# Half of w1 behind the router's weights and the first half of x, in the queue of loads

**Profiler page.** How to read it: one execution, slowest core, us unless ns; L and a number is a source line. 1 busy time by engine, 2 the same in 40 slices (tenths; PEclk the granted TensorE clock), 3 DMA queues, 4 the chain that set the end, 5 groups by cost and what they waited for, 6 DMA issues and landing times.

```text
span 300.0 us, 4801 instructions
## 1 busy us (share of the span) xinstructions
PE 288.5 (96%) x1415; PEld 239.8 (80%) x1415; DVE 175.3 (58%) x296; ACT 128.5 (43%) x218; POOL 85.1 (28%) x152
## 2 busy tenths in 40 slices
PE   8799999899699999999999999999999999999994
PEld 3598887688578888888888888888888888888893
DVE  4799999954937554543345535864386543452352
ACT  2698685633825324343234333634154342341132
POOL 0201081015490996310222201010475441220000
PEclk9899999999999999999999999999999999999999
DMA  6954232211144474334333244032665244400003
GB/s 166 403 220 153 83 104 73 78 54 46 48 159 154 126 238 160 91 115 140 105 124 120 74 138 140 1 109 84 163 198 215 74 140 138 142 0 0 3 35 140
DMA packets 22965, 35.64 MB, mean 119 GB/s; under 512 B 4068, under 2 KB 12388, under 8 KB 22948
## 3 DMA queue, kind: packets, MB, share of 16 engines
q1 hardware_dynamic: 21844, 35.09, 35.7%
q10 hardware_dynamic: 1104, 0.35, 0.5%
HBM read 32.29 MB, written 2.10 MB: 115 GB/s over the span
## 4 chain that ended last, share of the span: by engine, by line
PE 75%; DVE 14%; DMA 4%; SPq 4%; ACT 1%; issue 1%; DVEq 0%
PE ps L377 21%; PE ps L378 21%; PE ps L379 21%; DVE w1q L997 4%; PE ps L515 3%; DMA w_room<-w_dram 3%; DVE y_lo L897 3%; SPq L319 2%; PE ps L574 2%; PE ps L546 2%; PE ps L544 2%; DVE w1q L1010 2%; PE ps L488 1%; ACT w1q L697 1%; SPq L239 1%
## 5 line engine op out<-in xcount | busy, mean ns | idle before, releaser
L377 PE MATMUL ps<-y_hi,wgu_hi 128*128 128x512 f32 x176 | 68.8, 391 | 0.0
L378 PE MATMUL ps<-y_lo,wgu_hi 128*128 128x512 f32 x176 | 68.8, 391 | 0.0
L379 PE MATMUL ps<-y_hi,wgu_lo 128*128 128x512 f32 x176 | 68.5, 389 | 0.0
L1119 DVE TENSOR_TENSOR act<-silu_g,ps 128x512 f32<-128x512 f32 x22 | 15.1, 685 | 57.7 <-PE ps L515 57.7
L1279 POOL CAST ad<-adr 128x64 fp32r<-128x64 f32 (+1 forms) x22 | 8.6, 390 | 139.3 <-PE ps L379 122.0
L682 ACT ACTIVATE act_hi<-act 128x512 fp32r<-128x512 f32 x22 | 13.9, 632 | 63.7 <-DVE act L1119 63.7
L379 PEld LDWEIGHTS ps<-y_hi,wgu_lo 128*128 128x128 f32 x176 | 33.0, 188 | 7.1
L377 PEld LDWEIGHTS ps<-y_hi,wgu_hi 128*128 128x128 f32 x176 | 33.0, 188 | 6.2
L378 PEld LDWEIGHTS ps<-y_lo,wgu_hi 128*128 128x128 f32 x176 | 33.1, 188 | 5.9
L377 PE MATMUL ps<-act_hi,wd_hi 128*128 128x512 f32 x88 | 34.5, 392 | 0.0
L378 PE MATMUL ps<-act_lo,wd_hi 128*128 128x512 f32 x88 | 34.5, 392 | 0.0
(11 more groups left out here) (158 smaller groups left out, 523.2 us busy)
## 6 DMA issues: line engine op xcount, KB each, us to landing
wgu<-wgu_dram SPq DMA_DIRECT2D x22, 512.0 KB, 3.3
blr<-bgu_dram SPq DMA_DIRECT2D x88, 64.0 KB
wd<-wd_dram SPq DMA_DIRECT2D x22, 256.0 KB, 4.0
y<-x_dram SPq DMA_DIRECT2D x4, 512.0 KB, 8.2
out_dram<-y SPq DMA_DIRECT2D x7, 256.0 KB, 2.9
w<-w_dram SPq DMA_DIRECT2D x2, 512.0 KB, 8.1
w_room<-w_dram SPq DMA_DIRECT2D x2, 512.0 KB, 10.1
bdr<-bd_dram SPq DMA_DIRECT2D x8, 128.0 KB
```

Of the source, the lines that this page charges most:

```text
L377: nc.tensor.matmul(out, w_hi, r_hi, start=start, stop=False, skip_group_check=True)
L378: nc.tensor.matmul(out, w_hi, r_lo, start=False, stop=False, skip_group_check=True)
L379: return nc.tensor.matmul(out, w_lo, r_hi, start=False, stop=stop, skip_group_check=True)
L1119: TT(act[:, s], silu_g[:, s], ps[:, UP], ALU.mult).then_inc(v_act, 1)
```

**Old kernel.**

| | before |
|---|---|
| median of 3 runs | 302.15 us (301.02 to 302.94) |
| profiled execution, its own time | 302.08 us |
| its span in the trace | 300.0 us |
| TensorE busy | 288.5 us (96%) |
| TensorE weight loads busy | 239.8 us (80%) |
| VectorE busy | 175.3 us (58%) |
| ScalarE busy | 128.5 us (43%) |
| GpSimd busy | 85.1 us (28%) |
| mean granted clock of TensorE | 0.992 |
| chain that ended last, by engine | PE 75%, DVE 14%, DMA 4%, SyncE's queue 4% |

**Reference program.**

```python
def L0(x, language_ids, W, Wr, A, B):            # mixture of 8 rank-16 adapters
    logits = x @ Wr.T + 5.0 * one_hot(language_ids)
    gates = softmax over the top 2 of logits, zero elsewhere
    h = einsum('btd,erd->bter', x, A)
    return x @ W.T + 2.0 * einsum('bter,bte,eor->bto', h, gates, B)

def L1(x, weight, scale_log, codebook, lora_A, lora_B):   # quantised weight
    lora_delta = lora_B @ lora_A * 0.5
    scale = exp(scale_log)                        # one per row and group of 128
    normalized = (weight + lora_delta) / scale
    quantized = cb[searchsorted(thresholds, normalized)]  # 8 levels, from codebook
    return x @ (quantized * scale + lora_delta).T

x = x + L0(x, ...)
x = x + L1(x, ...)
x = x + L2(x, ...)    # gated MLP, 512 -> 1376 -> 512, with adapters
x = x + L3(x, ...)    # adapter of rank 16
```

**Change tried.** The load of the first half of w1 (512 KB), which was the second of SyncE's queue, is issued after `aw` (272 KB) and the first half of x (two loads of 512 KB). Nothing else is changed.

```diff
             sp.dma_start(lora1[:], t["lora1"].rearrange("r (u n) -> r u n", u=2)).then_inc(ld_l1, 16)
-            load_w1(0)
             sp.dma_start(aw[:], chunks(t["aw"])).then_inc(ld_aw, 16)
             load_x(0)
+            load_w1(0)
             load_x(1)
             for c in range(0, KC, 2):
                 sp.dma_start(w0[:, c:c + 2], w0v[:, c:c + 2]).then_inc(ld_w0[c // 2], 16)
```

**Outcome.** Run time went up by 0.85%.

The changed kernel took 304.20 us, the median of 7 runs (303.87 to 305.00), beside 301.62 us for the kernel before in 7 runs of the same kind (301.02 to 302.94). The ratio is 1.0085, with a 95% interval of 1.0060 to 1.0111: slower by about 2.6 us. The 302.15 us given for the kernel before is the median of the first 3 of its 7 runs. In the two profiled executions the span grew from 300.0 to 302.0 us.

What follows compares the result with a forecast made beforehand. TensorE was taken as the limit over the whole span, but VectorE as carrying the chain from 14.90 to 59.73 us. The sum was 302.15 + 2.2 = 304.3 us, within 302.8 to 306.2.

Steps and rivals of the forecast that it cites:

- The chain of waits between 14.9 and 59.7 us runs through VectorE, so what moves VectorE there moves the end.: From VectorE's wait for w0 (14.90 us) to w1's transposes (59.73 us): VectorE has hardly a gap, and TensorE waits for it.
- The first half of w1 lands where the first half of x did, near 11.1 us.: Load of w1: same bytes ahead of it, so VectorE's first sum on it moves from 7.46 to 11.1 us, by 3.6 us.
- Of the delay of 3.6 us, the wait of 1.36 us for w0 absorbs a part; 2.2 us remain.: VectorE before w0: 3.6 - 1.36 = 2.2 us are left, added to 302.15 us.
- The router starts 1.3 us earlier, perhaps loses its half clock, and nobody gains from it.: TensorE's router: starts at about 9.9 us instead of 11.15, perhaps without half clock at 13 to 14 us; off the chain.
- Layer 0 starts 0.8 us later, and TensorE's later wait for the transposes hides it.: TensorE at layer 0: starts about 0.8 us later, as w0's low parts move from 18.11 to 20.3 us; hidden later.
- TensorE will be idle for over 2 us before the transposes of w1, and may get the half clock there, at the price of 1.7 us.: TensorE at w1's transposes: half clock for 3.4 us after the idle time would add 1.7 us, giving 306.0 us.
- the slower outcome: Whole kernel: ends over 1% slower, 306.0 us, if TensorE gets the half clock at w1's transposes; chance of slower 0.23.

**Why the prediction was right, and where it was not.**

**The main cause of the slower kernel is VectorE's later start on w1.** The load now lies behind `aw` and the first half of x, VectorE works in program order, and its first sum on w1 (w1 + `lora_delta`) stands ahead of all it does on w0. With nothing changed but a wait that held this first sum back to 11.04 us, in the old order of loads, the kernel took 304.01 us; the changed kernel took 304.20, the kernel before 301.62 to 301.81.

The steps of the prediction, one by one:

- *The chain of waits between 14.9 and 59.7 us runs through VectorE, so what moves VectorE there moves the end.* Right. The first operation on w0 moved by 2.14 us, the transposes of w1 by 1.99, the end of the span by 2.0. With the load yet one place later, the first sum and the transposes both moved by 3.20 us.
- *The first half of w1 lands where the first half of x did, near 11.1 us.* Right: 11.05 us.
- *Of the delay of 3.6 us, the wait of 1.36 us for w0 absorbs a part; 2.2 us remain.* Right: 3.59 and 2.14 us. The time was forecast as 304.3 us and came out at 304.20. That it came so close is partly luck: the forecast started from 302.15 us, the median of 3 runs, and 7 runs put the kernel before at 301.62. The rise was forecast as 2.2 us and measured as 2.6.
- *The router starts 1.3 us earlier, perhaps loses its half clock, and nobody gains from it.* Right in kind. It started 1.70 us earlier, some 0.4 us more than the bytes alone explain, and the clock was full where it had been 0.50. VectorE needs the router's logits only behind the work it is late with, so none of this reached the end.
- *Layer 0 starts 0.8 us later, and TensorE's later wait for the transposes hides it.* Right: 21.07 us for 20.22, and it did not reach the end. It was hidden at VectorE's earlier results too, and not only at the transposes.
- *TensorE will be idle for over 2 us before the transposes of w1, and may get the half clock there, at the price of 1.7 us.* This step, which carried the slower outcome and not the forecast itself, failed. That wait was 0.95 us before and stayed at 0.97 us. The tile that TensorE works on ahead of it waits for VectorE too: it starts right behind VectorE's last low parts of its input, 3.96 us before the transposes in the kernel before and 3.97 us in the changed one, and so moves with them. The added idle time stood before layer 0 instead, 3.57 us of it, and the half clock followed there, from 21 to 24.4 us. The prediction had moved the router's start earlier and layer 0's start later, but had not added up the gap between them: the router ended near 17.5 us, layer 0 began at 21.07. The price, 1.7 us of TensorE's work, was right. The place made it free: with 8 matmuls on a zeroed tile in the gap the clock stayed full in layer 0, and the kernel took 304.29 us, no less.

Why that half clock costs nothing is seen in who waits. In layer 0 and the first of layer 1 TensorE and VectorE run side by side, and TensorE ends this stage waiting for VectorE (0.97 us before the transposes). Time given to TensorE there turned into more waits: 1.9 us in all after the start of layer 0, against 0.97. With the clock kept full TensorE was 1.35 us ahead at the transposes of the gates (32.32 us for 33.67) and 0.01 us ahead at 49 us. There is a limit to this: with the load one place later, the clock cost TensorE 2.5 us in layer 0, and its wait before the transposes was down to 0.86 us.

The page "PSUM — Partial Sum Buffer" of the Trainium skill, section "Engine vs sequencer instructions", says that the queues of ScalarE, VectorE and GpSimd are strict FIFO. The trace agrees: VectorE stood idle for 4.21 us before its first sum on w1, though the bias of the router, which does not need w1, was behind it in the program; put in front, that work was done at 8.46 to 9.12 us.

The clock is told by rows: 1.2 GHz (0.50) from 12.1 to 15.5 us in the kernel before, where the matmuls began again after a wait of 1.77 us, and from 21 to 24.4 us in the changed kernel, after one of 3.57 us. The page "TensorE: Matmul & The Clock Gate" of the Trainium skill, section "What's actually happening", says that the chip sets this clock by how busy the engine has recently been, between 1.2 and 2.4 GHz. The rows agree: they show these two levels, and both stretches at the lower one came after a wait. A wait did not always bring it, as the last section shows.

What stays open: the medians differ by 2.6 us where the profiled spans differ by 2.0. The interval of the ratio (1.8 to 3.3 us) holds both, and against the 9 further runs of the kernel before the difference is 2.4 us, so the runs do not tell whether more than VectorE's 2.0 us is in it.

**What to carry to other kernels.**

Before a load is moved in a queue, look for the first instruction that needs it and for what its engine has to do behind that instruction: where the chain goes through an engine that works in order, that engine passes on the whole delay, less the idle time that it already has before its next wait. TensorE's earlier start and its full clock were worth nothing here, as the chain of that stage went through VectorE. If the load has to come late, the work that does not need it belongs ahead of the first use: the router's bias and two low parts of x moved ahead brought 0.9 us back.

**What the runs showed of the hardware that was not expected.**

The same wait of TensorE was followed by half clock in some executions and by full clock in others. The wait for `tg`, a tile of the MLP that a DMA fills, some 20 us behind the transposes of w1, lasted 2.3 us in all six traces. In four of them (the kernel before, the changed kernel, the one with matmuls in the gap, the one with the added wait alone) the granted clock stayed at 1.00 behind it. In the one with VectorE's order changed it was 0.62 and 0.53 from 82 to 86 us, and in the one with w1 behind both halves of x 0.82, 0.50 and 0.83 from 86 to 92 us. These two took 241.0 us from the transposes to the end where the kernel before and the changed one took 240.3. The page "TensorE: Matmul & The Clock Gate" of the Trainium skill, section "What's actually happening", says that the point where the clock changes varies between runs of the same kernel. The runs here agree: the mean granted clock of the kernel with VectorE's order changed was 0.988 in the traced execution and 0.997 in two others. For the reader of a profile this means that 0.7 us of such a difference can belong to the execution and not to the change. Shorter waits came before the half clock as well. With VectorE's order changed TensorE began layer 0 at 19.60 us, after a wait of 1.95 us, and the clock was at half from 21.0 to 24.4 us. It stayed full where 8 matmuls on a zeroed tile stood in the gap and left a wait of 1.31 us.
